# Cross-attention on one core: searches and scores of two steps in one group, three score banks, one side bank

### Which function is being tuned?

```python
a = layer_norm(audio_kv) * gamma + beta
Q, K, V = x @ Wq.T, a @ Wk.T, a @ Wv.T          # split into 16 heads of 16
scores = einsum('bhtd,bhsd->bhts', Q, K) * 16 ** -0.5
scores = where(mask, scores, -inf)
attn = softmax(scores, axis=-1)
out = einsum('bhts,bhsd->bhtd', attn, V).transpose(0, 2, 1, 3).reshape(B, 256, 256)
return x + tanh(gate) * (out @ Wo.T)
```

### What does the change do?

The loop over steps on TensorE goes in pairs: the searches and the four score halves of both steps are issued in one group, then all side units of the pair but the last, then the mixes, then the last side unit. Score banks go from two to three and are counted across batches, side banks from two to one. A V unit now makes two chunks of V in one bank, and SIDES has seven V units in place of thirteen. The copy of the mixed bank moves from the even to the odd step.

```diff
-    25: "V0 V1", 27: "V2 V3", 29: "O1 V4", 31: "V5 V6", 33: "V7", 35: "V8", 37: "M3 V9",
-    39: "K4", 41: "K5", 43: "O2 K6", 45: "K7", 47: "V10", 49: "M0 V11", 51: "V12",
+    25: "V0", 27: "V1", 29: "O1", 31: "V2", 33: "V3", 35: "V4", 37: "M3",
+    39: "K4", 41: "K5", 43: "O2 K6", 45: "K7", 47: "V5", 49: "M0", 51: "V6",
...
-MIXED_COPY = {2 * -(-SC * (q + 1) // 2) % STEPS: q for q in range(QUADS)}
+MIXED_COPY = {2 * -(-SC * (q + 1) // 2) % STEPS + 1: q for q in range(QUADS)}
...
-SCORE_BANKS, FOUND_BANKS, SIDE_BANKS = 2, 3, 2
+SCORE_BANKS, FOUND_BANKS, SIDE_BANKS = 3, 3, 1
...
-PE_ORDER = "fAfBf"
+PE_ORDER = "fAfBfCfDf"
...
+        def v_chunks(index):
+            return [c for c in (2 * index, 2 * index + 1) if c < SC]
...
-                last = [n for n in range(at - HALVES, at) if n % HALVES % SCORE_BANKS == at % SCORE_BANKS][-1]
-                wait(pe, probs_ready, HALVES * b + last + 1)
+                nth = HALVES * b + at
+                wait(pe, probs_ready, nth - SCORE_BANKS + 1)
...
             def body(b):
-                for k in range(STEPS):
-                    finds = iter(searches(b, k))
+                for k in range(0, STEPS, 2):
+                    finds = iter(searches(b, k) + searches(b, k + 1))
                     for what in PE_ORDER + "f" * FINDS:
-                        if what in "AB" and exists(b):
-                            score(b, k, "AB".index(what))
+                        if what in "ABCD" and exists(b):
+                            score(b, k + "ABCD".index(what) // 2, "ABCD".index(what) % 2)
...
-                    for step in MIXES.get(k, ()):
-                        of = b - (k == 0)
-                        if exists(of):
-                            mix(of, step)
-                    for kind, index, n, at in side_units(b, k):
-                        free_side(b, at)
-                        unit(kind, index, n, at)
...
+                    units = side_units(b, k) + side_units(b, k + 1)
+                    early = units[:-1] if exists(b) else []
+                    for part in (early, None, units[len(early):]):
+                        if part is None:
+                            for step in MIXES.get(k, ()):
+                                of = b - (k == 0)
+                                if exists(of):
+                                    mix(of, step)
+                            continue
+                        for kind, index, n, at in part:
+                            free_side(b, at)
+                            unit(kind, index, n, at)
```

More of the change, by code:

```diff
@@ L354, in weight_bank @@
         def weight_bank(n):
-            return (found[:, 1, :], found[:, 2, :], scores[:, 0, :], scores[:, 1, :])[n]
+            return (found[:, 1, :], found[:, 2, :], scores[:, 0, :], scores[:, 2, :])[n]
         def normalise(engine, c):
@@ L501, in free_side @@
                         free_first(last)
-                    if slot == SIDE_BANKS + 1:
+                    if slot == SIDE_BANKS + 2:
                         pe.wait_ge(taken["W"], 4)
@@ L516, in unit @@
                 if kind == "V":
[L517 to L520, removed]
+                    for c in v_chunks(index):
+                        rows = P if c < SC - 1 else SLAST
+                        mm = project(side[0:rows, D * (c % 2):D * (c % 2 + 1)],
+                                     lambda part, i: (audio_hi, audio_lo)[part][:, i, P * c:P * c + rows],
+                                     lambda part, i: (w_hi, w_lo)[part][:, 1, i, :])
                 elif kind == "K":
@@ L588, in score @@
                 at = 2 * k + half
-                last = [n for n in range(at - HALVES, at) if n % HALVES % SCORE_BANKS == at % SCORE_BANKS][-1]
-                wait(pe, probs_ready, HALVES * b + last + 1)
-                if b == 0 and at < SCORE_BANKS:
-                    for first in last_first_unit(SIDE_BANKS + at):
+                nth = HALVES * b + at
+                wait(pe, probs_ready, nth - SCORE_BANKS + 1)
+                if nth < SCORE_BANKS:
+                    for first in last_first_unit(SIDE_BANKS + nth):
                         free_first(first)
@@ L598, in score @@
                 for j in range(2):
-                    mm = nc.tensor.matmul(scores[:, at % SCORE_BANKS, T * j:T * (j + 1)],
+                    mm = nc.tensor.matmul(scores[:, nth % SCORE_BANKS, T * j:T * (j + 1)],
                                           k_rows[first:first + ALL_ROWS, 2 * q + j, P * c:P * (c + 1)],
@@ L631, in mix @@
                 if q == 0:
-                    pe.wait_ge(taken["V"], SC * b + c + 1)
+                    pe.wait_ge(taken["V"], PER["V"] * b + c // 2 + 1)
                 if q == 0 and c == 0:
@@ L653, in body @@
                                 find(batch, b, q, n, at)
-                    for step in MIXES.get(k, ()):
-                        of = b - (k == 0)
-                        if exists(of):
-                            mix(of, step)
-                    for kind, index, n, at in side_units(b, k):
-                        free_side(b, at)
-                        unit(kind, index, n, at)
-                        if b == -1 and kind == "QP" and index == PER["QP"] - 1:
-                            later_setup()
+                    units = side_units(b, k) + side_units(b, k + 1)
[10 more added lines that the diff above has]
+                            unit(kind, index, n, at)
+                            if b == -1 and kind == "QP" and index == PER["QP"] - 1:
+                                later_setup()
             run_batches(pe, body)
@@ L744, in take @@
                         wait(act, mixed_done, STEPS * (n - 1))
[L745 to L748, removed]
+                    for c in v_chunks(index):
+                        rows = P if c < SC - 1 else SLAST
+                        last = nc.scalar.activation(
+                            v_rows[0:rows, n % 2, c, :, 0:HD],
+                            side[0:rows, D * (c % 2):D * (c % 2 + 1)].rearrange("p (h d) -> p h d", d=HD),
+                            ACT.Copy, scale=mask_t[0:rows, c, n:n + 1])
+                    last.then_inc(taken["V"], 1)
                 elif kind == "M":
@@ L769, in body @@
                             nc.scalar.activation(probs[:, k % PROBS, 2 * T * half:2 * T * (half + 1)],
-                                                 scores[:, at % SCORE_BANKS, :], ACT.Exp)\
+                                                 scores[:, (HALVES * b + at) % SCORE_BANKS, :], ACT.Exp)\
                                 .then_inc(probs_ready, 1)
@@ L958, in body @@
                     if k in MIXED_COPY:
-                        of, q = b - (k == 0), MIXED_COPY[k]
+                        of, q = b - (k == 1), MIXED_COPY[k]
                         if exists(of):
```

### Where does the old version spend its time?

The page is one execution under the profiler, slowest core; times in us unless marked ns, Lnnn a source line. Parts: engine busy times, 40 slices in busy tenths (PEclk is TensorE's granted clock), DMA queues, the critical chain, the costliest instruction groups (busy, mean ns, idle before and its releaser), DMA issues.

```text
span 901.7 us, 20295 instructions
## 1 busy us (share of the span) xinstructions
PE 853.8 (95%) x7773; PEld 563.2 (62%) x7773; DVE 673.2 (75%) x1659; ACT 626.3 (69%) x1173; POOL 258.0 (29%) x232
## 2 busy tenths in 40 slices
PE   5868999999999999999999999999999999999986
PEld 4835657666666666666666667666666667665543
DVE  7647777777888789777887888777978787787600
ACT  4501766788777867787777867787777867776752
POOL 6344400733035500733045501642054400000000
PEclk8855898999999999999999999999999999999955
DMA  4763476073823476083814475083915365160000
GB/s 136 168 85 56 71 154 102 1 108 104 140 43 52 75 155 113 1 125 98 142 31 61 65 170 99 6 121 99 155 16 70 73 81 86 25 90 1 25 1 12
DMA packets 45408, 72.53 MB, mean 80 GB/s; under 512 B 8808, under 2 KB 39032, under 8 KB 45312
## 3 DMA queue, kind: packets, MB, share of 16 engines
q1 hardware_dynamic: 44624, 71.24, 44.6%
q10 hardware_dynamic: 688, 0.00, 0.0%
HBM read 25.52 MB, written 6.34 MB: 35 GB/s over the span
## 4 chain that ended last, share of the span: by engine, by line
PE 86%; DVE 6%; ACT 3%; issue 3%; DMA 1%; POOL 0%; SPq 0%; ACTq 0%
PE found L620 24%; PE mixed L638 22%; PE sides L350 18%; PE scores L599 12%; DVE piece_max L800 3%; PE sides L537 2%; PE sides L556 2%; PE sides L581 2%; ACT k_parts L735 1%; PE sides L569 1%; PE sides L563 1%; ACT probs L769 1%; PE scores L350 1%; DVE k_parts L840 1%; DMA text<-in_x 1%
## 5 line engine op out<-in xcount | busy, mean ns | idle before, releaser
L800 DVE TENSOR_REDUCE piece_max<-found 128x1 f32<-128x400 f32 (+2 forms) x1024 | 544.1, 566 | 94.7 <-PE found L620 90.7
L769 ACT ACTIVATE probs<-scores 128x512 f32<-128x512 f32 x832 | 452.1, 596 | 151.6 <-PE scores L599 149.9
L620 PE MATMUL found<-k_rows,q_rows 52*128 52x400 f32 (+1 forms) x1024 | 351.9, 406 | 21.9 <-DVE piece_max L800 13.4
L599 PE MATMUL scores<-q_rows,k_rows 52*128 52x256 f32 x1664 | 317.0, 319 | 6.6 <-ACT probs L769 6.4
L620 PEld LDWEIGHTS found<-k_rows,q_rows 52*128 52x128 f32 x1024 | 192.8, 191 | 169.1 <-DVE piece_max L800 108.2
L599 PEld LDWEIGHTS scores<-q_rows,k_rows 52*128 52x128 f32 x1664 | 214.4, 191 | 24.1 <-ACT probs L769 13.9
L638 PE MATMUL mixed<-probs,v_rows 128*17 128x256 f32 x3328 | 229.2, 394 | 0.2 <-ACT probs L769 0.2
L638 PEld LDWEIGHTS mixed<-probs,v_rows 128*17 128x17 f32 x3328 | 77.5, 98 | 80.2 <-issue 23.1
L360 POOL TENSOR_SCALAR audio<-audio,mean_var,rstd 128x256 f32<-128x256 f32 x91 | 109.8, 1228 | 21.8 <-DVE rstd L906 21.8
L1001 POOL TENSOR_TENSOR rstd<-var_eps,minus_half 128x13 f32<-128x13 f32 x8 | 19.6, 2456 | 264.3 <-DVE var_eps L890 264.3
L840 DVE TENSOR_TENSOR k_parts<-sides,k_parts 128x400 fp32r<-128x400 f32 (+2 forms) x60 | 34.5, 575 | 62.9 <-ACT k_parts L735 62.9
(11 more groups left out here) (106 smaller groups left out, 709.3 us busy)
## 6 DMA issues: line engine op xcount, KB each, us to landing
k_rows<-k_parts SPq DMA_DIRECT2D x384, 100.1 KB
audio<-in_ctx SPq DMA_DIRECT2D x24, 512.0 KB, 5.0
q_rows<-q_scratch SPq DMA_DIRECT2D x48, 128.0 KB, 4.3
q_scratch<-q_parts SPq DMA_DIRECT2D x8, 512.0 KB, 6.8
text<-in_x SPq DMA_DIRECT2D x8, 256.0 KB, 2.9
residual<-in_x SPq DMA_DIRECT2D x8, 256.0 KB, 4.1
out_dram<-result SPq DMA_DIRECT2D x8, 256.0 KB, 2.8
k_rows<-bias_scratch SPq DMA_DIRECT2D x64, 13.0 KB
```

The lines of the kernel that those rows point to most:

```text
L599: mm = nc.tensor.matmul(scores[:, at % SCORE_BANKS, T * j:T * (j + 1)], k_rows[first:first + ALL_ROWS, 2 * q + j, P * c:P * (c + 1)], q_ro ...
L620: nc.tensor.matmul(found[:, at % FOUND_BANKS, 0:hi - lo], q_rows[first:first + ALL_ROWS, b % 2, pair, P * c:P * (c + 1)], k_rows[first:fir ...
L769: nc.scalar.activation(probs[:, k % PROBS, 2 * T * half:2 * T * (half + 1)], scores[:, at % SCORE_BANKS, :], ACT.Exp)\
L800: nc.vector.tensor_reduce(piece_max[:, q % 2, TC * j + c, piece:piece + 1], found[:, at % FOUND_BANKS, 0:width], AX.X, ALU.max).then_inc(f ...
```

### How fast was the old version?

| | before |
|---|---|
| median of 3 runs | 897.81 us (897.79 to 898.87) |
| profiled execution, its time | 903.52 us |
| profiled execution, its span | 901.7 us |
| TensorE matmul (PE) busy | 853.8 us, 95% of the span |
| VectorE (DVE) busy | 673.2 us, 75% |
| ScalarE (ACT) busy | 626.3 us, 69% |
| GpSimd (POOL) busy | 258.0 us, 29% |
| 360 to 460 us: PE, DVE, ACT busy | 98.72, 81.39, 76.34 us |
| 360 to 460 us: granted TensorE clock | 1.00 of full speed |

### What was predicted before the run?

TensorE was taken to bound the kernel, busy over 98% from 260 to 760 us. Bank waits of 35 us, K units' 37 us and up to 10 us of statistics gave +70 to +80 us: 968 us, range 920 to 1010.

### Did it help?

The kernel now needs 16.6% more time.

The changed kernel takes 1047.57 us (median of 4 runs, 1044.2 to 1051.09) against 897.93 us before: ratio 1.166, 95% interval 1.1622 to 1.1698, 150 us slower.

The account below looks back on a forecast made before the run.

Parts of the forecast that it names:

- Three banks for five searches: In the merged burst, fourth and fifth searches wait for reductions; net 0.17 us in each of some 208 pairs, 35 us.
- VectorE held behind a K unit: In bursts behind a K unit, the subtraction delays the first reduction: 0.66 us more in about 56 pairs, 37 us.
- 0.15 us less in each pair: Outside the burst, one saved entry takes about 0.15 us off the 0.3 us by which the burst ends later.
- 1.3 us for an undisturbed merged burst: Both steps' searches and scores on TensorE, run as one burst, take 1.3 us, 0.35 us less than before.
- strongest way to a faster kernel: If reductions do not hold the burst, 208 pairs save about 70 us, near 830 us; chance of faster 0.10.
- statistics: Statistics between VectorE's reductions may add up to 10 us.

### Why the direction was right and the size half of what it is

The main cause: the change puts five searches and four score halves of two steps into one burst on TensorE, with three banks for each kind, and removes the P times V that stood between the steps. TensorE, which runs them in order, now waits inside the burst until VectorE and ScalarE have taken the first results. Searches and scores with these waits went from 378.2 to 508.8 us, 131 of the 148 us between the two profiled executions; the rest is P times V and side units, 7.8 and 9.0 us. The matmuls are the same, and so are the reductions.

That the takers' pace makes the loss was shown by shortening them, in the changed kernel and in the one before alike: a reduction that reads 32 of 400 columns, an exponential that makes 64 of 512. The change cost 150 us with whole takers, 104 us with short reductions (971.44 against 867.20 us), 75 us with short reductions and exponentials (898.01 against 822.66 us), and 35 us when, besides, single side units stood ahead of P times V (857.21 us against the same 822.66). With nothing left out, that last edit alone took the changed kernel from 1047.57 to 1002.26 us. The shares depend on the order in which the waits are taken away, since they overlap, and the first step holds the clock too, which stayed at 1.00 from 100 to 930 us with short reductions. Of the last 35 us 30 lie in searches and scores (342.3 against 312.1 us): a merged burst of five searches behind P times V takes 1.50 us there, the two bursts of a pair before 1.41, and the bursts behind the 21 K units (projections of K, taken by ScalarE and then by VectorE) that still stand right before one take 1.98. No run takes this rest apart, and none undoes alone the pairing of V's chunks or the later copy of the mixed bank, so their share stays open.

The Trainium skill's page "Perfetto Trace Analysis", section "Optimization Strategy", says that a gap which repeats on the engine that should be saturated can mean too few buffers in SBUF or PSUM. The trace agrees: a gap ahead of a late search, mostly the fourth, in pair after pair, 76.9 us of idle TensorE in 194 places ended by a reduction.

Point by point, against a forecast of 968 us, 70 to 80 us more than before:

- **Three banks for five searches, so that the fourth waits for the first reduction and the fifth for the second: right as a mechanism, too short as the price of an ordinary burst.** The forecast had the fourth search near 1.1 us, the fifth near 1.6 us and the end near 1.97 us. Behind a transpose of the text they are 1.11, 1.60 and 1.97 us, but only 6 of the 157 bursts of five searches between 160 and 960 us stand there; the mean of the 157 is 2.40 us.
- **VectorE held behind a K unit, by the subtraction that takes it: right.** Forecast 0.66 us in about 56 bursts, 37 us; measured 2.73 us against 1.97, 0.76 us each, an estimate of 43 us in 56.
- **0.15 us less in each pair for one entry into the burst saved outside it, 31 us: wrong, the step that cost most.** No row stood behind this term. P times V and side units did not shrink but grew by 16.8 us, 48 us from the forecast; even with both takers short, before and after, they were 3 us longer and not 31 shorter. From the last start of P times V to a K unit's first it took 0.35 us (19.6 us in 56), and to a search's first 0.35 us before (72.4 us in 207).
- **1.3 us for an undisturbed merged burst, 0.35 us less than two: not borne out.** No run shows it. With both takers short and single side units ahead of P times V, the merged burst of five searches took 1.50 us, the two of before with the same short takers 1.41. The forecast read 1.68 us for the two from a single pair, in whose second burst the weight load of a search waits for a reduction (0.16 us, at 481.11 us): that burst took 0.89 us, where one of two searches takes 0.62 us with both takers short. The sum also slips: 1.97 is 0.29 us over 1.68, which less 0.15 makes 29 us in 208 pairs, not 35. The 1.3 us were also behind the forecast's strongest way to a faster kernel, near 830 us.
- **Other holders than K: undersized.** The forecast named only statistics, up to 10 us. From 160 to 960 us the bursts of five searches behind a unit that brings the row maxima into Q's rows take 2.49 us, behind a projection of Q 2.34, behind the output 2.33, behind the audio transposes 2.27, behind V 2.12. Over 1.97 us that is 26 us in 90 bursts (0.52 x 14, 0.37 x 12, 0.36 x 12, 0.30 x 12, 0.15 x 40).
- **The score banks were left out.** Four halves on three banks make the fourth wait for the first exponential. In the whole kernel this hides beside VectorE's wait, but it holds TensorE as soon as VectorE does not: with short reductions the mean burst still took 2.0 us, and 68.0 us of late weight loads ahead of scores were put down to exponentials, against 23.4 us with whole ones. With two score banks in place of three, and the second side bank given back, the kernel took 1087.35 us.
- **The clock was left out.** The granted clock averages 0.98 over 158 to 960 us after, 1.00 over 158 to 800 us before: an estimate of 16 us, part of the longer stretches above. With short reductions it stayed at 1.00, so this part too hangs on the takers' pace.

Thus 70 to 80 us became 150 us: of the some 70 us that were missing, 48 lie outside the burst, where a gain was booked that did not come, and the rest inside it. The mechanism named for the burst was the right one, but one taker was priced where there are two, each with the side units' takers in its program order.

### What carries over to other kernels?

When work is regrouped into longer runs, count what one run issues against its banks: each result beyond the banks waits for a taker, at the taker's pace and behind whatever stands before it in that engine's program. Work for other banks put between, here P times V, hides that pace, and its place matters too: a side unit issued right before a burst puts its takers ahead of the burst's own. Price a saved switch only from two rows that show the switch and its absence; and when one wait is removed, look for a second that ends shortly after it before counting the gain.

### What did the runs show of the hardware that was not expected?

- The clock fell ten times between 158 and 960 us in a kernel that is otherwise dense, each time behind two waits, one of 0.65 us and one of 0.83 to 0.99 us. In one place, after a wait of 0.98 us ahead of a search (560 to 561 us, TensorE busy 0.12 us of it), the clock was 0.50 from 562 to 565 us, and P times V of three steps, 24 matmuls that took 1.49 us at full clock in the changed kernel with short reductions, took 2.76 us. In the kernel with the grouping undone, where waits ahead of side units reached 2.3 us, the granted clock averages 0.84 from 160 to 960 us, against 0.98 in the change. The Trainium skill's page "TensorE: Matmul & The Clock Gate", section "A second HAM failure mode: psum-queue depth-cycling", tells of such swings between the two levels, in a bf16 kernel, when TensorE idles briefly between groups of matmuls while it cycles through PSUM banks; these traces show such swings too.
- Not each such wait brings a fall. Of 26 waits of 0.8 to 1.0 us in the changed kernel from 158 to 960 us ten came just before one, and with short reductions the clock stayed at full speed from 100 to 930 us, although waits of up to 0.96 us stand there too. Which waits let it fall was not tried.
